# An attention stage on one core: 55 written-out steps become a loop of 12 rounds of four

## The chip, the cores and the metric

The kernel runs on one NeuronCore of a Trainium2 chip. The metric is the device time of one execution in microseconds; each time given for a kernel is the median of several runs. A core has five engines with instruction streams of their own: TensorE (PE, matrix products), VectorE (DVE), ScalarE (ACT), GpSimd (POOL) and SyncE (SP, which issues transfers). Each engine has a sequencer, which reads its instructions, waits on semaphores, computes with registers and branches, and hands the others to the engine proper.

## The reference

Four graph layers over 3125 nodes of 256 features and 50000 edges (source, destination), each added to its input and normalised by rows. The change lies in the third, which runs the attention below twice (l = 0, 1) ahead of a small dense network:

```python
q = (h @ Wq).reshape(n, H, DK)          # H = 8 heads, DK = 32
k = (h @ Wk).reshape(n, H, DK)
v = (h @ Wv).reshape(n, H, DV)
e = jnp.sum(q[dst] * k[src], axis=-1) / np.sqrt(DK)
m = jax.ops.segment_max(e, dst, num_segments=n)
a = jnp.exp(e - m[dst])
z = jax.ops.segment_sum(a, dst, num_segments=n)
alpha = a / (z[dst] + 1e-09)
msg = v[src] * alpha[:, :, None]
agg = jax.ops.segment_sum(msg, dst, num_segments=n).reshape(n, H * DV)
out = agg @ Wo
return _layer_norm(out + h, g, b)
```

Edges are sorted by destination.

## The kernel before

The kernel is a sequence of stages, each with one program for each engine, and a barrier between stages: loading the edges and building tables, aggregate / dense0, aggregate / dense1, then per attention layer project / attend / after_attention, and the last dense stages. The sorting stage ahead of the tables is jumped over when the edges come sorted.

Edges are cut into tiles of 128, paired with the block of 128 nodes ("bin") to which they belong: 416 tile-bin pairs in all (K), in 52 batches (NBATCH) of G = 8. Four slots of buffers (SLOTS) turn by batch.

attend(layer) is a software pipeline over these batches. Each engine has a function step(i, slot), which at index j = 0 to 7 does a part of the work of several batches at once: one-hot matrices of batch i, queries and scores of batch i - 1, the segment maxima and weights of batch i - 2, the messages and sums after that. The order of each engine's work is this written order; engines wait for one another by semaphores that count up, so nearly every wait has a target that grows with the batch (b), the group of four (b * 4 + ...), or the pair (k).

On DVE one batch has, by line: L1726 products of queries and keys (4 times), L1733 sums over a head (4), L1746 and L1748 maxima at the ends of a tile, L1753, L1763, L1768, L1774, L1777, L1780 and L1785 the chain that makes segment maxima, L1793, L1797 and L1803 what they leave to the weights, L1810, L1819 messages (4), L1826 a rescaling of one bin's sum, and L1836 additions to the bins (8). The bin's address in t.acc differs from pair to pair: places(), L625, loads four addresses at once into registers of the sequencer, at j = 0 and at j = 4. PE does the same for the query bins. On PE, L1561 are the queries, L1574, L1579, L1589 and L1591 turn small tiles for the chain of maxima, L1604 sums the messages of a tile. ACT makes one-hots (L1644, L1649), copies and exponentials (L1680 to L1688). SP moves tables and a turned copy of the edge counts in quarters (L1488, L1495, L1508, L1510). POOL gathers rows by index, and its program is written out in every version.

Two helpers drive step over the batches. over_batches writes out the first four steps, makes a hardware loop (Fori) of rounds of four steps, and writes out what is left, with lag more steps for the pipeline's tail; inside the loop the batch is a register expression. each_batch writes out all steps, with numbers throughout. Before the change, attend uses each_batch on PE, ACT, DVE and SP, and the two aggregate stages use over_batches. The dense stages have a like helper, over_bins (its Fori is L83), in rounds of two bins.

Of the kernel before, what the change touches and what calls it, by code (L numbers as in the profile page):

```python
# [31 lines left out]
SLOTS = 4  # L32
NBATCH = -(-(NT + NB - 1) // (G * SLOTS)) * SLOTS
# [24 lines left out]
def over_batches(eng, step, lag=0, last=False):  # L58

    for i in range(SLOTS):
        step(i, i)
    rounds = NBATCH // SLOTS - last
    with eng.Fori(1, rounds) as n:
        for slot in range(SLOTS):
            step(n * SLOTS + slot, slot)
    for i in range(rounds * SLOTS, NBATCH + lag):
        step(i, i % SLOTS)


def each_batch(eng, step, lag=0):

    for i in range(NBATCH + lag):
        step(i, i % SLOTS)


# [1273 lines left out]
def attend(nc, t, d, layer):  # L1351
# [12 lines left out]
    with ExitStack() as ctx:  # L1364
# [91 lines left out]
        def in_loop(i):  # L1456
            return not isinstance(i, int)
# [4 lines left out]
        def has_batch(b):  # L1462
            return in_loop(b) or 0 <= b < NBATCH

        def batch_of(i, j, lag):

            return i + (j - lag) // G

        def place(slot, j, lag):

            n = (slot * G + j - lag) % (SLOTS * G)
            return n // G, n % G

        def quarter(slot):
            first, blocks = QUARTERS[slot]
            return slice(first * P, (first + blocks) * P), blocks

        def count_rows(b, slot):
            return b * (P // SLOTS) + (layer * (NBATCH // SLOTS) * P - slot * (P // SLOTS))

        @block.sync
        def _(sp):
            def load_counts(b, slot):
                if in_loop(b) or b >= 2:
                    sp.wait_ge(wide_ready, b - 1)
                    sp.sem_inc(waited_by_sync, 1)
                cols, blocks = quarter(slot)
                sp.dma_start(counts_in[:, slot % 2, 0:blocks * P], d.edge_counts[bass.ds(count_rows(b, slot), P), cols]  # L1488
                             ).then_inc(counts_loaded[slot % 2], 16)

            def store_counts(b, slot):
                sp.wait_ge(counts_kept, 2 * (b + 1))
                sp.sem_inc(waited_by_sync, 1)
                cols, blocks = quarter(slot)
                sp.dma_start(d.counts_turned[cols, bass.ds(count_rows(b, slot), P)].rearrange("(c p) n -> p c n", p=P),  # L1495
                             counts_out[:, slot % 2, 0:blocks * P].rearrange("p (c n) -> p c n", c=blocks)
                             ).then_inc(counts_stored[slot % 2], 16)

            def step(i, slot):
                if has_batch(i):  # L1500
                    load_counts(i, slot)
                if has_batch(i - 1):
                    store_counts(i - 1, (slot - 1) % SLOTS)
                if not has_batch(i):
                    return
                if in_loop(i) or i >= 2:
                    sp.wait_ge(seg_max_ready, i - 1)
                sp.dma_start(masks[:, slot % 2, :], d.masks[bass.ds(i * G, G), :, :].rearrange("k h n -> (k h) n")  # L1508
                             ).then_inc(fresh_loaded[slot % 2], 16)
                sp.dma_start(links[:, slot % 2, 0:2 * G], d.links[bass.ds(i * 2 * G, 2 * G)].partition_broadcast(H)  # L1510
                             ).then_inc(fresh_loaded[slot % 2], 16)
            each_batch(sp, step, lag=1)
            sp.wait_ge(counts_stored[0], NBATCH // 2 * 16)
            sp.wait_ge(counts_stored[1], NBATCH // 2 * 16)

# [13 lines left out]
        def _(pe):  # L1529
# [77 lines left out]
            def step(i, slot):  # L1607
                for j in range(G):
# [22 lines left out]
                        spread_shrink(i - 2, (slot - 2) % SLOTS)  # L1631
                    if has_pair(s - PART):
                        part(batch_of(i, j, PART), s - PART, *place(slot, j, PART))
            each_batch(pe, step, lag=3)

        @block.scalar
        def _(act):
            def find_onehot(i, k, slot, j):

                half = j // HG  # L1640
                if j % HG == 0 and (in_loop(i) or i >= SLOTS):
                    act.wait_ge(part_done, k + HG - SLOTS * G)
                    act.sem_inc(distance_free, 1)
                act.activation(onehot[:, slot, j, :], t.node[:, :], ACT.Abs, scale=-1.0,  # L1644
                               bias=t.dst_at[:, bass.ds(k, 1)]).then_inc(distance_ready, 1)
                if j % HG == HG - 1:
                    act.wait_ge(distance_ready, k + 1)
                    four = onehot[:, slot, half * HG:(half + 1) * HG, :]
                    act.activation(four, four, ACT.Relu, scale=-1.0, bias=1.0).then_inc(onehot_ready, 1)  # L1649

            def copy_turned(b, half):
                act.wait_ge(onehot_turned, 2 * b + half + 1)
                if in_loop(b) or b >= 1:
                    act.wait_ge(query_done, (b - 1) * G + (half + 1) * HG)
                act.copy(onehot_t[:, half, :, :], turned_bank[:, :].rearrange("p (j n) -> p j n", j=HG)
                         ).then_inc(onehot_t_copied, 1)

            def widen_counts(b, slot):
                act.wait_ge(counts_loaded[slot % 2], (b - slot % 2) * 8 + 16)
                if in_loop(b) or b >= 1:  # L1660
                    act.wait_ge(counts_turned, 2 * b)
                act.sem_inc(waited_by_scalar, 1)
                n = quarter(slot)[1] * P
                act.copy(counts_wide[:, 0:n], counts_in[:, slot % 2, 0:n]).then_inc(wide_ready, 1)

            def keep_counts(b, slot, half):
                act.wait_ge(counts_turned, 2 * b + half + 1)
                if half == 0 and (in_loop(b) or b >= 2):
                    act.wait_ge(counts_stored[slot % 2], (b - slot % 2) * 8)
                act.sem_inc(waited_by_scalar, 1)  # L1670
                blocks = quarter(slot)[1]
                lo, hi = half * HG * P, min(blocks, (half + 1) * HG) * P
                act.copy(counts_out[:, slot % 2, lo:hi], turned_bank[:, 0:hi - lo]).then_inc(counts_kept, 1)

            def find_weights(b, slot):
                par = slot % 2
                act.wait_ge(below_ready, b + 1)
                if in_loop(b) or b >= 1:
                    act.wait_ge(message_ready, b * (G // 2))
                act.activation(weight, below[:, par, :], ACT.Exp, scale=SCALE).then_inc(weight_ready, 1)  # L1680
                z = t.rows[:, slot, :, 0:W].rearrange("p j (h e) -> p j h e", h=H)[:, :, :, DK]
                act.activation(z, below[:, par, :].rearrange("p (j h) -> p j h", j=G), ACT.Exp,  # L1682
                               scale=SCALE).then_inc(weight_ready, 1)
                if in_loop(b) or b >= 1:
                    act.wait_ge(drop_ready, b)
                    if in_loop(b) or b >= 2:
                        act.wait_ge(shrink_used, b - 1)
                    act.activation(shrink[:, :], drop[:, :], ACT.Exp, scale=SCALE).then_inc(shrink_ready, 1)  # L1688

            def step(i, slot):  # L1690
                for j in range(G):
                    if j == 0 and has_batch(i - 1):
                        widen_counts(i - 1, (slot - 1) % SLOTS)
                    if j == 3 and has_batch(i - 1):
                        keep_counts(i - 1, (slot - 1) % SLOTS, 0)
                    if j == 7 and has_batch(i - 1):
                        keep_counts(i - 1, (slot - 1) % SLOTS, 1)
                    if j == 1 and has_batch(i - 1):
                        copy_turned(i - 1, 1)
                    if j == HG + 1 and has_batch(i):  # L1700
                        copy_turned(i, 0)
                    if j == 5 and has_batch(i - 2):
                        find_weights(i - 2, (slot - 2) % SLOTS)
                    if has_batch(i):
                        find_onehot(i, i * G + j, slot, j)
            each_batch(act, step, lag=3)

        @block.vector
        def _(dve):
# [128 lines left out]
            def step(i, slot):  # L1838
                for j in range(G):
# [23 lines left out]
                    if j == 5 and has_batch(i - 2):  # L1863
                        compare(i - 2, slot % 2)
                        if in_loop(i) or i >= 3:
                            find_drop(i - 2)
            each_batch(dve, step, lag=3)


def after_attention(nc, t, d, layer):  # L1870
# [546 lines left out]
```

## Time and profile before

| | |
|---|---|
| median of 3 runs | 3757.65 us (3755.91 to 3762.32) |
| profiled execution, its own time | 3762.32 us |
| its span, first to last instruction | 3760.6 us |
| busy: PE, DVE, ACT, POOL | 80%, 76%, 50%, 47% of the span |
| mean granted clock of TensorE | 0.938 of full speed |

A busy share is that of the whole span; stages differ, so a change in one stage is read from that stage. Times in rows are microseconds from the span's start unless marked ns. A name such as DVEq or PEldq is the sequencer of that engine; its register operations, branches, register loads and waits are not counted as busy time of the engine. "L1726" is line 1726 of the kernel. "issue" as the cause of idle time means that the engine waited for nothing that the profile shows.

### The profile page before, as it was taken

Reading aid. Unit: us, or ns where it says so; the run is one execution under the profiler, and the core shown is the slowest. Engines: PE = TensorE matmul, PEld = TensorE weight load, DVE = VectorE, ACT = ScalarE, POOL = GpSimd, SP = SyncE. Lnnn points to the kernel's source line nnn. Section 1 sums busy time; section 2 is a strip of 40 time slices with the busy share of each in tenths; the row PEclk is TensorE's granted clock in tenths of the full one; section 3 lists DMA queues with packets and bytes.
Section 4 is the critical chain, followed back from the end, with each engine's and each line's share of the span. In section 5 each row is a group of like instructions: output and inputs, shape, how many; then the busy total and the mean of one; then the engine's idle time right before and its main releaser. Section 6 shows DMA issues by size and latency. Waiting matters only on the chain. (4 is left out here: it accounts for less than half of the span.)

```text
span 3760.6 us, 66907 instructions
## 1 busy us (share of the span) xinstructions
PE 3008.2 (80%) x15504; PEld 1987.5 (53%) x15504; DVE 2852.9 (76%) x7298; ACT 1874.3 (50%) x4622; POOL 1761.5 (47%) x1766
## 2 busy tenths in 40 slices
PE   3688888668888877388888888588888888679797
PEld 2344444434444445266656565375656665469644
DVE  5677777667777754639999999828999999832466
ACT  2477777557777753145555554135555555123201
POOL 3577777467777730035555554016555555000000
PEclk8899999889999999689999999689999999789899
DMA  4566766346666640146666665037667776010382
GB/s 133 165 215 216 220 220 213 119 142 219 214 220 216 218 137 1 65 156 201 203 205 203 202 200 146 14 105 213 200 200 202 206 203 201 16 35 18 115 294 91
DMA packets 295656, 617.14 MB, mean 164 GB/s; under 512 B 122977, under 2 KB 175894, under 8 KB 295446
## 3 DMA queue, kind: packets, MB, share of 16 engines
q0 software_dynamic: 119808, 385.20, 35.9%
q1 hardware_dynamic: 172128, 226.38, 17.3%
q10 hardware_dynamic: 3510, 3.20, 0.3%
q8 instruction: 78, 1.28, 0.1%
q14 instruction: 132, 1.08, 0.1%
HBM read 471.75 MB, written 142.88 MB: 163 GB/s over the span
## 5 line engine op out<-in xcount | busy, mean ns | idle before, releaser
L1524 POOL DMA_INDIRECT rows<-dram_kv,src_idx x832 | 786.4, 945 | 712.7 <-PE bank L1604 332.0
L685 POOL DMA_INDIRECT rows<-dram_x_parts,src_idx x832 | 891.8, 1072 | 301.3 <-issue 252.8
L708 PE MATMUL bank<-src_onehot_a,dst_onehot_a 128*128 128x512 fp8e4 (+1 forms) x3640 | 807.0, 357 | 48.6 <-DVE acc L822 48.5
L1604 PE MATMUL bank<-rows,edge_node 128*128 128x264 f32 x1664 | 560.0, 420 | 16.2 <-DVE acc L1836 5.8
L1561 PE MATMUL bank<-queries,node_edge 128*128 x1664 | 514.2, 393 | 27.7 <-issue 14.4
L708 PEld LDWEIGHTS bank<-src_onehot_a,dst_onehot_a 128*128 128x128 bf16 x3640 | 321.9, 98 | 317.2 <-issue 79.8
L822 DVE TENSOR_TENSOR acc<-bank,acc 128x257 f32 (+1 forms) x832 | 351.1, 422 | 172.0 <-PE bank L727 109.2
L803 DVE TENSOR_SCALAR src_onehot_a<-node_halves,slot_half,slot_one 128x1600 uint16<-128x1600 uint16 x520 | 366.6, 706 | 0.0
L1836 DVE TENSOR_TENSOR acc<-bank,acc 128x264 f32 x832 | 348.8, 419 | 4.9 <-PE bank L1604 4.3
L762 ACT CAST row_counts<-bank 128x512 uint16<-128x512 f32 x416 | 240.1, 577 | 220.3 <-PE bank L708 220.2
L1561 PEld LDWEIGHTS bank<-queries,node_edge 128*128 128x128 f32 x1664 | 289.0, 194 | 79.5 <-issue 51.6
L1604 PEld LDWEIGHTS bank<-rows,edge_node 128*128 128x128 f32 x1664 | 269.8, 192 | 97.2 <-DVE rows L1819 50.3
L1726 DVE TENSOR_TENSOR s<-bank,rows 128x512 f32<-128x512 f32 x416 | 281.3, 676 | 39.8 <-DMA rows<-dram_kv,src_idx 37.2
L723 PE MATMUL bank<-rows,onehot_a 128*128 128x257 bf16 (+1 forms) x832 | 228.6, 275 | 103.4 <-DMA rows<-dram_x_parts,src_idx 82.4
L1644 ACT ACTIVATE edge_node<-node,dst_at 128x128 f32<-128x128 f32 x832 | 306.5, 393 | 5.9 <-PEq L105 5.9
L765 ACT ACTIVATE bank<-bank,keep 128x512 f32<-128x512 f32 x416 | 275.4, 662 | 63.0 <-ACT row_counts L762 21.6
L932 PE MATMUL bank<-ident,work 128*128 128x128 f32 x500 | 112.0, 323 | 222.3 <-DVE work L1283 86.6
L750 ACT ACTIVATE onehot_a<-node,dst_at 128x128 bf16<-128x128 f32 x832 | 263.4, 389 | 45.9 <-PE bank L695 45.5
L1819 DVE TENSOR_TENSOR rows<-rows,bank 128x512 f32<-128x512 f32 x416 | 281.5, 677 | 1.2 <-ACT rows L1682 0.6
L1733 DVE TENSOR_REDUCE scores<-s 128x16 f32<-128x512 f32 x416 | 277.1, 666 | 0.3
L813 DVE SCALAR_TENSOR_TENSOR row_counts<-row_counts,keep,bank 128x512 uint16<-128x512 uint16 (+1 forms) x312 | 191.3, 613 | 98.2 <-PE bank L708 78.6
L725 PE MATMUL bank<-rows,onehot_a 128*128 128x256 bf16 x832 | 227.5, 273 | 0.0
(291 smaller groups left out, 4743.6 us busy)
## 6 DMA issues: line engine op xcount, KB each, us to landing
dram_edge_counts<-row_counts SPq DMA_DIRECT2D x104, 800.0 KB
rows<-dram_edge_counts SPq DMA_DIRECT2D x25, 800.0 KB
rows<-dram_counts_turned SPq DMA_DIRECT2D x25, 800.0 KB
counts_in<-dram_edge_counts SPq DMA_DIRECT2D x78, 192.0 KB
dram_counts_turned<-counts_out SPq DMA_DIRECT2D x78, 192.0 KB, 2.3
rows<-dram_x_parts,src_idx POOLq DMA_INDIRECT x832
rows<-dram_kv,src_idx POOLq DMA_INDIRECT x832
dram_kv<-kv_out SPq DMA_DIRECT2D x50, 260.0 KB
```

Of the source, the lines that this page charges most:

```text
L685: pool.indirect_dma_start(t.rows[:, slot, j, 0:3 * width // 2], None, table, bass.IndirectOffsetOnAxis(t.src_i[:, k:k + 1], 0)).then_inc(g ...
L708: mm = pe.matmul(counts(c), dst_onehot[:, ring, n, :], src_onehot[:, ring, n, :].bitcast(F8)[:, edges(c)], start=c in ON_DVE and n == 0, s ...
L803: dve.tensor_scalar(src_onehot[:, ring, n - 1, :], t.halves[:, :], t.slot_half[:, bass.ds(at + (n - 1), 1)], t.slot_one[:, bass.ds(at + (n ...
L822: dve.tensor_tensor(acc, part(j), acc, ALU.add).then_inc(added, 1)
L1524: pool.indirect_dma_start(t.rows[:, slot, j, :], None, d.kv, bass.IndirectOffsetOnAxis(t.src_i[:, k:k + 1], 0)).then_inc(gathered[slot], 16)
L1561: pe.matmul(t.ps[1 + j // 2 % 2][:, j % 2 * D:(j % 2 + 1) * D], onehot_t[:, j // HG, j % HG, :], t.q[:, bass.ds(bin_ * D, D)], start=True, ...
L1604: pe.matmul(t.ps[3 + j % 2][:, 0:W], onehot[:, slot, j, :], t.rows[:, slot, j, 0:W], start=True, stop=True).then_inc(part_done, 1)
L1644: act.activation(onehot[:, slot, j, :], t.node[:, :], ACT.Abs, scale=-1.0, bias=t.dst_at[:, bass.ds(k, 1)]).then_inc(distance_ready, 1)
L1726: dve.tensor_tensor(product[:, :, :], queries, t.rows[:, slot, j:j + 2, 0:D], ALU.mult).then_inc(product_ready, 1)
L1733: dve.tensor_reduce(scores[:, slot % 2, j * H:(j + 2) * H], product[:, :, :].rearrange("p a (h e) -> p (a h) e", h=H), AX_X, ALU.add).then ...
L1819: dve.tensor_tensor(out, values, w.to_broadcast([P, 2, H, DK]), ALU.mult).then_inc(message_ready, 1)
L1836: dve.tensor_tensor(acc, t.ps[3 + j % 2][:, 0:W], acc, ALU.add).then_inc(added, 1)
```

## The change

each_batch goes, and the four engines' programs of attend are driven by over_batches:

```diff
-def each_batch(eng, step, lag=0):
-
-    for i in range(NBATCH + lag):
-        step(i, i % SLOTS)
...
-            each_batch(sp, step, lag=1)
+            over_batches(sp, step, lag=1)
...
-            each_batch(pe, step, lag=3)
+            over_batches(pe, step, lag=3)
...
-            each_batch(act, step, lag=3)
+            over_batches(act, step, lag=3)
...
-            each_batch(dve, step, lag=3)
+            over_batches(dve, step, lag=3)
```

over_batches, as it stands in both versions:

```python
def over_batches(eng, step, lag=0, last=False):
    for i in range(SLOTS):
        step(i, i)
    rounds = NBATCH // SLOTS - last
    with eng.Fori(1, rounds) as n:
        for slot in range(SLOTS):
            step(n * SLOTS + slot, slot)
    for i in range(rounds * SLOTS, NBATCH + lag):
        step(i, i % SLOTS)
```

## Rows read from the trace of the kernel before

**Rows 1.** Busy us (x instructions) by stretch: PE, PEld, DVE, ACT, POOL; clock, DMA, GB/s.
```profile
300.00:600.00 300.00, 265.02 (x1610) 144.50 (x1608) 236.25 (x464) 230.31 (x493) 233.60 (x219) 1.00 0.69 218
1700.00:2300.00 600.00, 507.93 (x2523) 360.33 (x2522) 584.48 (x1643) 310.91 (x824) 344.31 (x365) 1.00 0.69 202
```
**Rows 2.** Waits in attention, 1700 to 2300: us in total, times, longest.
```profile
DVE acc L1826 <- issue: 2.4, 10, 0.6
...
PE bank L1589 <- DVE work L1785: 51.7, 46, 1.5
PE bank L1574 <- DVE laid_out L1753: 23.9, 45, 0.6
```
**Rows 3.** DVE in order of time, one batch of attention: start, duration.
```profile
2000.14 0.67 DVE L1733 TENSOR_REDUCE scores<-s 128x16 f32<-128x512 f32 x1
...
2001.08 0.22 DVE L1763 TENSOR_TENSOR_SCAN chain_max<-links,chain_max,bank 8x16 f32<-8x16 f32 x1
2001.33 0.18 DVE L1768 TENSOR_TENSOR_SCAN full_max<-links,chain_max 8x16 f32<-8x16 f32 x1
2001.44 0.67 DVE L1726 TENSOR_TENSOR s<-bank,rows 128x512 f32<-128x512 f32 x1
2002.03 0.68 DVE L1819 TENSOR_TENSOR rows<-rows,bank 128x512 f32<-128x512 f32 x1
...
2008.10 0.67 DVE L1726 TENSOR_TENSOR s<-bank,rows 128x512 f32<-128x512 f32 x1
2008.87 0.43 DVE L1826 SCALAR_TENSOR_TENSOR acc<-bank,acc 128x264 f32 x1
...
2014.17 0.23 DVE L1763 TENSOR_TENSOR_SCAN chain_max<-links,chain_max,bank 8x16 f32<-8x16 f32 x1
```
**Rows 4.** A fetch queue, 1990 to 2130 (attention), then 280 to 660 (aggregation): packets, MB.
```profile
q14 instruction: 9, 0.07, 0.1%
...
q14 instruction: 2, 0.02, 0.0%
```
**Rows 5.** Sequencer records by line: ns min/median/max, first and last start.
```profile
L818 DVEq ALU_OP  x616: 40/40/58, 172.7 to 1328.6; - x154
...
L625 DVEq FUSED_REGOPS  x242: 46/46/100, 173.8 to 1327.7; - x121
...
L625 DVEq TENSOR_LOAD <-acc_at x91: 339/658/828, 1705.8 to 2296.9; - x91
```
**Rows 6.** DVE in dense1, written out, then looped; records of its Fori.
```profile
1504.03 0.18 DVE L909 BATCH_NORM_AGGREGATE mv<-stats 128x2 f32<-128x6 f32 x1
1504.13 0.39 DVE L1176 TENSOR_TENSOR s<-acc,col_mean 128x256 f32<-128x256 f32 x1
...
1527.77 0.18 DVE L909 BATCH_NORM_AGGREGATE mv<-stats 128x2 f32<-128x6 f32 x1
1528.19 0.42 DVE L1176 TENSOR_TENSOR s<-acc,col_mean 128x256 f32<-128x256 f32 x1 [0.24 <-issue]
...
1530.35 0.18 DVE L909 BATCH_NORM_AGGREGATE mv<-stats 128x2 f32<-128x6 f32 x1
1530.47 0.43 DVE L1176 TENSOR_TENSOR s<-acc,col_mean 128x256 f32<-128x256 f32 x1
...
L83 DVEq FUSED_REGOPS  x90: 62/63/99, 1401.7 to 3743.3; - x90
...
L83 DVEq ALU_OP  x90: 40/40/45, 1408.4 to 3747.4; - x90
L83 DVEq COMPARE_BRANCH  x90: 50/56/63, 1408.5 to 3747.5; - x90
```
**Rows 7.** DVE's waits in the aggregation loop, 300 to 600.
```profile
DVE acc L822 <- issue: 15.7, 42, 0.6
```
**Rows 8.** DVE's jump over the sorting stage, and what follows it.
```profile
L235 DVEq COMPARE_BRANCH  x1: 67/67/67, 9.7 to 9.7; - x1
...
L153 DVEq DRAIN  x1: 52/52/52, 12.8 to 12.8; - x1
```

## The prediction

> **What bounds the kernel now.** I read the page's busy times by engine, then the busy time by stretch, then who waited for whom in the attention stage, then VectorE's (DVE's) instructions in order of time, and last the records of the sequencers (register operations, branches, register loads) and of instruction fetching. The changed steps run in two stretches, one per attention layer. In the middle of the first DVE is busy 584.5 of 600 us, PE 508, ACT 311, POOL 344 [rows 1]; PE's granted clock is 1.00 there. In one such stretch DVE's largest wait is 2.4 us, for "issue", and PE waits for DVE, 76 us of it [rows 2]. So the attention stage is as long as DVE's chain of instructions: one batch of eight tiles takes 13.09 us (the scan of L1763 starts at 2001.08 and again at 2014.17) [rows 3]. Whatever delays DVE there is paid in full; what delays another engine has to use up its slack first.
>
> **What the change does.** It replaces 55 written-out steps per layer by the first four, a loop of 12 rounds of four, and the three of the tail. So 48 batches per layer, 96 in all, run in the loop, on PE, ACT, DVE and SP; POOL stays written out. Work, tiles, semaphores and order are the same, and no wait is added. Three things are new. (1) Numbers that were constants become registers: semaphore targets, and addresses. (2) 12 branches per engine and layer, of which the last falls through: 22 taken ones on each engine. (3) The instructions are fetched once per round or held, where now every one is fetched once.
>
> *Removed:* fetching. In 140 us of attention the queue that serves the engines other than PE brings 9 instruction packets of 0.07 MB [rows 4]; DVE shows no wait of that kind worth naming [rows 2], so I count the saving as nothing.
>
> *Register operations on DVE, how many.* The aggregation stages already run through over_batches. There the sequencer makes one ALU_OP per new target: 616 at L818, that is 7 for each of 88 looped batches with 8 adds, so a number once made is reused but every new one is made; and a FUSED_REGOPS before most register loads, 242 at L625 [rows 5]. Counted through the attention code in the same way, a looped batch adds 8 for the adds (k+1), 4 for the products (k+2), 4 for the scores, 2 for the addresses of the register loads and some 5 others, about 23. Targets like b and b+1 are made once and cost nothing where they are used again.
>
> *What one costs.* In the column-normalising loop of dense1 both forms stand in one trace. From L909 to L1176 takes 0.10 us written out; inside a round, with one FUSED_REGOPS between them, 0.12; across the back edge 0.42, with an ALU_OP, a branch and a FUSED_REGOPS recorded at 40, 56 and 63 ns [rows 6]. So 0.16 us of records make 0.32 us of delay: an operation holds the sequencer for about twice its recorded time, 0.08 us for a 40 ns one.
>
> *Where it shows.* DVE's sequencer runs ahead of its engine, so most of the 23 hide behind instructions of 0.4 to 0.68 us. It cannot run ahead of an instruction that waits for the one before it on DVE. Three times per batch such a short one is followed by an instruction that needs a new target: L1753 then L1733, L1768 then L1726, L1803 then L1726. The second of these pairs stands in [rows 3] (the others are alike): 0.18 us long, and followed after 0.11, so nothing but the pair itself lies between. I take the whole 0.08 three times. From below this is nothing, if the numbers are made earlier. The fourth place is L1826, which needs a register load that DVE's sequencer waits for: it starts 0.77 us after L1726, where the other L1726 of [rows 3] is followed after 0.59, so 0.18 us are lost already. The load's address now needs an operation ahead of it: 0.08 more. The load ahead of L1819 (j = 4) is among the short ones (the loads take 339 to 828 ns [rows 5]) and leaves room; if it also took 0.66, the median, 0.1 to 0.2 would come on top. Sum: 4 x 0.08 = 0.32 us a batch, times 96 = 31 us. From above: in the aggregation loop DVE loses 15.7 us in 300 us to its own sequencer ahead of the adds [rows 7], which at 219/8 = 27.4 batches [rows 1] is 0.57 us a batch, 55 us. I take 0.32, as the places can be named one by one, and keep 0 and 0.57 as ends.
>
> *The branch itself.* A back edge costs 0.32 us by [rows 6], but at the end of a batch DVE has a 0.67 us score [rows 3] and an add ahead of it, so I take 0.2; 22 x 0.2 = 4 us (0 to 7). The Trainium skill (Advanced Engine Details and Errata, section Control Flow Timing) gives about 108 ns for a compare-and-branch, by which 22 of them would be 2.4 us; the trace's own edge is longer.
>
> *Is the loop's head still there?* The aggregation loops fetch next to nothing: 2 packets in 380 us [rows 4], and each edge costs 0.3 us. So their bodies stay held. Their DVE body has 464/27.4 = 17 engine instructions a batch, 68 a round; attention has 1643 in 365/8 = 45.6 batches, 36 a batch, 144 a round [rows 1], with as many sequencer instructions beside them. No loop of this kernel is that long, so the trace doesn't show whether it fits. It shows the price if it doesn't: when DVE jumps over the sorting code, the branch is at 9.7 us and the next instruction at 12.8 [rows 8], 3.1 us, or 2.8 more than a held edge. Against it stand nothing but the unknown size; for it stands that the instructions come in 8 KB packets (0.07 MB in 9 [rows 4]), that a round of attention on DVE needs three or four of these where aggregation needs two or three, and that the fetching runs ahead past the body's end and must put its packet somewhere. I take the miss as the likelier case: 22 x (0.2 + 2.8) = 66 us. Ends: 0 and 70.
>
> The Trainium skill (Runtime: NRT & Kernel Launch, section Instruction fetch mechanics) says that an engine other than TensorE holds 512 instructions, and that a taken branch to a target outside the held window stalls for a fetch. No run here shows that for a loop yet.
>
> *Other engines.* PE gets about 27 register operations a batch (2.4 us by 0.09 us each); its cover is the 92 of 600 us in which it is idle [rows 1] and its wait for L1785 and L1753, 76 us in 46 batches or 1.6 us a batch [rows 2]. If that cover is too thin, scores or maxima reach DVE late. ACT, half idle, makes some 18. SP issues four transfers a batch, each with an address operation now, and has most of 13 us for them. I cost all three at nothing.
>
> **Sum.** 31 + 66 = 97 us. The profiled execution took 3762.32 us (span 3760.6) and would become 3859; it is the slowest of the three runs, and their median, 3757.65, becomes 3855. That is the forecast.
>
> **Rivals.**
> 1. *Held loop.* The body fits, edges cost 0.2: 31 + 4 = 35 us, 3793. For it: every loop in this trace is held. Against it: none is half as long. If only one layer misses, 66/2 + 31 + 2 = 66 us, 3824.
> 2. *All hidden.* The targets are made early enough, edges hide behind the add: 0 to 7 us, 3758 to 3765. For it: within a round of dense1 a register operation shows with 0.02 us (0.12 against 0.10 [rows 6]). Against it: DVE is idle for 2.6% of the time, and has little to hide anything in.
> 3. *Faster.* The register load ahead of L1826 takes 0.34 us (as the shortest do [rows 5]) because its new address operation moves it off whatever lengthens it. Then the 0.18 us lost there vanish; it decides when the load falls below some 0.45 us. Alone, with everything else hidden, that is 96 x 0.18 = 17 us: 3741. Nothing in the trace says why the loads differ, so this stays thin.
> 4. *PE turns late.* With 0.35 us a batch on top for maxima that reach L1793 late: 34 us more, 3890 with the miss, 3827 without.
>
> **Chances.** Miss in both layers 0.45, in one 0.13, held 0.27, PE late 0.05, hidden 0.06, faster 0.04. About 0.2% (7.5 us) is what a measurement of this kernel can tell from no change. Hidden counts as same, with 0.01 of the held case; all above is slower: faster 0.04, same 0.07, slower 0.89. The range runs from 3775 (held, with half of the 0.32) to 3885 (miss, with the upper ends of 0.57 a batch and of the edges), which leaves out hidden, faster and the top of PE late.
>
> **What would show it.** Right: DVE's batch in the middle of a round 0.3 us longer than 13.09, with "issue" ahead of L1733, L1726 and L1826 at the named places; every fourth batch 3 us longer, with fetch packets that keep coming in the loop; DVE's busy share down from 97%. Held: fetch packets vanish in the attention stretches and every fourth batch is 0.2 us longer. Wrong altogether: DVE waits for PE or ACT, or the batch stays at 13.09.

## The result, and the profile after

The changed kernel takes 3890.09 us (median of 4 runs, 3885.94 to 3891.78), the kernel before, run beside it, 3756.78 us: 1.0353 times as long [1.0335, 1.0371], 133 us more. The forecast of 3855 us had the direction and, as the runs below show, the mechanism; the time lies 5 us above the range. The profiled execution has a span of 3887.8 us, 127.2 more than before.

*Where it went.* The scan of the chain of maxima runs once per batch, so the starts of its 51 like instances measure a stage. The records of that line before, one row for each layer (ns min/median/max, first and last start):

```profile
L1763 DVE TENSOR_TENSOR_SCAN chain_max<-links,chain_max,bank x51: 224/225/233, 1685.8 to 2341.2; 8x16 f32<-8x16 f32 x51
...
L1763 DVE TENSOR_TENSOR_SCAN chain_max<-links,chain_max,bank x51: 224/225/235, 2563.0 to 3218.7; 8x16 f32<-8x16 f32 x51
```

The same records after (line numbers are six lower):

```profile
L1757 DVE TENSOR_TENSOR_SCAN chain_max<-links,chain_max,bank x51: 225/225/235, 1685.5 to 2404.0; 8x16 f32<-8x16 f32 x51
...
L1757 DVE TENSOR_TENSOR_SCAN chain_max<-links,chain_max,bank x51: 225/225/234, 2624.4 to 3346.2; 8x16 f32<-8x16 f32 x51
```

That is 655.4 + 655.7 = 1311.1 us before and 718.5 + 721.8 = 1440.3 after: 129.2 us more, so the whole loss lies in the two attention stages. The busy times by stretch, against [rows 1], say on whom it fell:

```profile
300.00:600.00 300.00, 263.94 (x1604) 144.16 (x1603) 235.22 (x462) 229.71 (x492) 233.59 (x219) 1.00 0.69 217
1700.00:2300.00 600.00, 486.82 (x2285) 334.73 (x2284) 541.86 (x1490) 282.04 (x746) 310.91 (x329) 0.97 0.63 182
```

The aggregation stretch is as it was. In attention DVE, busy 584 of 600 us before, is busy 542, and each other engine does less too: nobody took over as the bound. Its waits in that stretch, against [rows 2]:

```profile
DVE s L1720 <- issue: 29.7, 8, 3.9
DVE acc L1820 <- issue: 7.3, 31, 0.4
DVE s L1720 <- PE bank L1555: 6.9, 2, 3.5
DVE work L1740 <- issue: 2.8, 3, 0.9
```

L1720 is the product that opens a round. Ten back edges (the taken branches from a round's end to its start) fall into the stretch; at eight of them DVE waits for "issue", at two the profile names PE's bank, 36.6 us in all. The three waits at L1740 come some 10 us behind a back edge. PE's waits for DVE in the same stretch:

```profile
PE bank L1583 <- DVE work L1779: 39.1, 42, 1.0
PE bank L1598 <- DVE acc L1830: 33.9, 10, 3.6
PE bank L1568 <- DVE laid_out L1747: 19.3, 33, 0.6
```

For the maxima (first and third row) PE waits no longer than it did, 51.7 and 23.9 us in [rows 2]; the second row, one wait for each edge, was 1.2 us in three waits before.

One back edge in DVE's order of time:

```profile
1746.20 0.41 DVE L1830 TENSOR_TENSOR acc<-bank,acc 128x264 f32 x1
1750.39 0.69 DVE L1720 TENSOR_TENSOR s<-bank,rows 128x512 f32<-128x512 f32 x1 [3.79 <-issue]
```

The sequencers' records of the loop itself, for the same edge:

```profile
L65 ACTq COMPARE_BRANCH  x1: 45/45/45, 1745.6 to 1745.6; - x1
...
L65 ACTq FUSED_REGOPS  x1: 73/73/73, 1745.8 to 1745.8; - x1
...
L65 DVEq COMPARE_BRANCH  x1: 56/56/56, 1746.0 to 1746.0; - x1
...
L65 DVEq FUSED_REGOPS  x1: 92/92/92, 1750.1 to 1750.1; - x1
```

ACT's next instruction follows its branch after 0.2 us, DVE's after 4.1. All 22 edges of DVE lie between 3.83 and 4.24 us, 4.03 in the mean. The queue of fetch packets, 1990 to 2130, brings more than before (9 packets in [rows 4]), though the code is a loop now:

```profile
q14 instruction: 12, 0.10, 0.2%
```

A batch inside a round, against [rows 3]:

```profile
2016.92 0.17 DVE L1747 TENSOR_TENSOR laid_out<-own_pair,ends 64x16 f32<-64x16 f32 x1
2017.09 0.69 DVE L1727 TENSOR_REDUCE scores<-s 128x16 f32<-128x512 f32 x1
...
2018.03 0.23 DVE L1757 TENSOR_TENSOR_SCAN chain_max<-links,chain_max,bank 8x16 f32<-8x16 f32 x1
2018.29 0.18 DVE L1762 TENSOR_TENSOR_SCAN full_max<-links,chain_max 8x16 f32<-8x16 f32 x1
2018.46 0.69 DVE L1720 TENSOR_TENSOR s<-bank,rows 128x512 f32<-128x512 f32 x1
...
2022.52 0.15 DVE L1797 TENSOR_TENSOR drop<-bank,first_max 1x8 f32<-1x8 f32 x1
2022.68 0.69 DVE L1720 TENSOR_TENSOR s<-bank,rows 128x512 f32<-128x512 f32 x1
...
2025.26 0.67 DVE L1720 TENSOR_TENSOR s<-bank,rows 128x512 f32<-128x512 f32 x1
2026.11 0.43 DVE L1820 SCALAR_TENSOR_TENSOR acc<-bank,acc 128x264 f32 x1 [0.19 <-issue]
...
2031.51 0.23 DVE L1757 TENSOR_TENSOR_SCAN chain_max<-links,chain_max,bank 8x16 f32<-8x16 f32 x1
```

And the rows of the kernel before for the first and third pair:

```profile
2000.05 0.17 DVE L1753 TENSOR_TENSOR laid_out<-own_pair,ends 64x16 f32<-64x16 f32 x1
...
2005.47 0.15 DVE L1803 TENSOR_TENSOR drop<-bank,first_max 1x8 f32<-1x8 f32 x1
2005.56 0.69 DVE L1726 TENSOR_TENSOR s<-bank,rows 128x512 f32<-128x512 f32 x1
```

The batch takes 13.48 us (2018.03 to 2031.51) where it took 13.09. From start to start the four pairs that the prediction names went from 0.09 to 0.17, 0.11 to 0.17, 0.09 to 0.16 and 0.77 to 0.85 us: 0.29 of the 0.39.

### The profile page after: what moved, and what is told of

Same layout as the page of the kernel before. It is cut to its first block and busy times, and to the rows that moved or that the text cites. A ratio compares the mean times of both kernels' runs of the same rounds, so it can differ in the third digit from the quotient of the medians.

```text
span 3887.8 us, 72004 instructions
## 1 busy us (share of the span) xinstructions
PE 3064.0 (79%) x15504; PEld 2002.7 (52%) x15505; DVE 2879.3 (74%) x7298; ACT 1877.0 (48%) x4622; POOL 1761.1 (45%) x1766
## 5 line engine op out<-in xcount | busy, mean ns | idle before, releaser
L1598 PE MATMUL bank<-rows,edge_node 128*128 128x264 f32 x1664 | 583.3, 435 | 87.8 <-DVE acc L1830 83.3
L1555 PE MATMUL bank<-queries,node_edge 128*128 x1664 | 535.8, 406 | 43.7 <-DVE s L1720 33.2
L1720 DVE TENSOR_TENSOR s<-bank,rows 128x512 f32<-128x512 f32 x416 | 284.7, 684 | 120.1 <-issue 73.5
L1598 PEld LDWEIGHTS bank<-rows,edge_node 128*128 128x128 f32 x1664 | 277.6, 197 | 176.6 <-DVE acc L1830 121.9
L1667 ACT CAST counts_out<-bank 128x512 uint16<-128x512 f32 x208 | 99.5, 479 | 287.7 <-PE bank L1545 287.7
```

What stands on the lines that cost most here:

```text
L1555: pe.matmul(t.ps[1 + j // 2 % 2][:, j % 2 * D:(j % 2 + 1) * D], onehot_t[:, j // HG, j % HG, :], t.q[:, bass.ds(bin_ * D, D)], start=True, ...
L1598: pe.matmul(t.ps[3 + j % 2][:, 0:W], onehot[:, slot, j, :], t.rows[:, slot, j, 0:W], start=True, stop=True).then_inc(part_done, 1)
L1720: dve.tensor_tensor(product[:, :, :], queries, t.rows[:, slot, j:j + 2, 0:D], ALU.mult).then_inc(product_ready, 1)
```

## The experiments

All but the two in dense1 are timed against the kernel before, on the same chip.

**Whose loop costs it.** Two kernels. One is the changed kernel with DVE written out again:

```diff
-            over_batches(dve, step, lag=3)
+            each_batch(dve, step, lag=3)
```

> PE, ACT and SP run through the loop, DVE is written out again. If all of the 133 us are DVE's own (register operations and back edges on its sequencer), the time goes back to that of before, 3757 us within 8. If the loops of PE, ACT or SP are late at their own back edges or by their register operations, part of the 133 us stays: 10 us or more above 3757.

The other is the kernel before with DVE alone looped:

```diff
-            each_batch(dve, step, lag=3)
+            over_batches(dve, step, lag=3)
```

> The other half: only DVE runs through the loop. DVE's own cost alone gives 3890 us within 8, as in the full change. If the loops of the other engines add to it, it is lower than 3890 by what they add.

Measured: 3751.11 us (ratio 0.9983 [0.9974, 0.9993]) with DVE written out, 3892.97 us (1.0357 [1.0334, 1.0379]) with DVE alone looped. So the loss is DVE's own; the loops of PE, ACT and SP cost nothing and may give 6 us. Their rounds are held: in the run with DVE written out, TensorE's rounds have 597 records (weight loads and matmuls included), ACT's 171 and SP's 63, and a branch is followed within 0.17 to 0.28 us.

**Is it the place of the round in the instruction memory?** Dummy increments of a semaphore that nobody reads, ahead of DVE's loop in the first layer, move all its later code, both loops with it. Nothing in the loop changes. The first of two runs, the other has 24 in place of 56:

```diff
+            if layer == 0:
+                for _ in range(56):
+                    dve.sem_inc(pad, 1)
```

> The full change, with 56 semaphore increments that nothing waits for ahead of DVE's loop in the first layer; they move both loops of DVE by 56 instructions. In the changed kernel's trace each round of 323 DVE instructions brings fetch packets at instructions 2, 14, 51, 188 and 307: the body begins 48 instructions ahead of a block's end and reaches 19 instructions into a fourth block of 128. Moved by 56 it has 120 in its first block and ends in its third. If the 3.75 us of each back edge are a fetch of a body that is one block too long, 22 of them fall to some 0.3 us each: 3890 - 76 = 3814 us, and the fetch packets of the loop vanish. If the edge is long for another reason (the length of the body, the register set-up of a round, other engines), it stays at 3890.

> The control to the one with 56: 24 such increments, after which the body still reaches into a fourth block (24 + 128 + 128 + 43). If what matters is the block that the body ends in, this stays at 3890 us within 8, with 22 long edges. If the increments themselves, or any shift of the code, change the edge, it falls here too.

With 56: 3792.83 us (1.0096 [1.0079, 1.0113]). With 24: 3891.1 us (1.0353 [1.0336, 1.0371]). In the run with 56, DVE's largest waits in 1700 to 2300:

```profile
DVE acc L1824 <- issue: 12.3, 44, 0.4
DVE scores L1731 <- issue: 0.4, 1, 0.4
```

its fetch packets in 1990 to 2130:

```profile
q14 instruction: 1, 0.01, 0.0%
```

and its scans:

```profile
L1761 DVE TENSOR_TENSOR_SCAN chain_max<-links,chain_max,bank x51: 224/225/233, 1682.7 to 2360.3; 8x16 f32<-8x16 f32 x51
...
L1761 DVE TENSOR_TENSOR_SCAN chain_max<-links,chain_max,bank x51: 225/225/235, 2578.4 to 3254.2; 8x16 f32<-8x16 f32 x51
```

The wait at the round's first product is gone, and so are DVE's packets; its edges take 0.29 to 0.32 us. The stages take 677.6 + 675.8 = 1353.4 us: 42.3 above before is what registers and held edges cost, 86.9 below the changed kernel is what 22 misses (edges at which the round's start must be fetched) add, 3.95 us each. The sequencer's records agree: 22 x (4.03 - 0.29) = 82 us, and the waits at L1740, which this run does not have, are 5.6 us over both layers.

By the medians the same two steps are 35 and 97 us (4.4 a miss). What lies outside the scans took 2449.5, 2447.5 and 2437.3 us in the profiles of before, after and this run. In the run with 136 increments, further down, it took 2438.2, with the edges as long as in the changed kernel, so these 10 us don't belong to the edges; why they differ is open.

**Fewer edges.** DVE in rounds of eight batches, so that five edges per layer are taken and not eleven:

```diff
+    with eng.Fori(0, (NBATCH - SLOTS) // 8) as n:
+        for i in range(8):
+            step(n * 8 + SLOTS + i, i % SLOTS)
...
-            over_batches(dve, step, lag=3)
+            over_eights(dve, step, lag=3)
```

> DVE alone gets rounds of eight batches (the other engines keep four): some 646 instructions a round, which cannot be held, but 5 taken back edges a layer instead of 11. If each edge costs a fetch of 4.45 us (the 98 us between the full change and the one that is held, over 22), 12 edges fewer take 53 us off: 3837. If the cost belongs to the length of what is fetched, so to the instructions rather than the edges, it stays near 3890.

Measured: 3827.41 us (1.0183 [1.0166, 1.02]), 63 us less for twelve edges fewer. That is 5.2 us an edge by the medians (by the scans 51 us, 4.25 an edge), where 53 us were expected. The loss goes with the number of edges.

**What does an edge cost with the transfers quiet, and with them busy?** In the kernel before, dummy increments lengthen two loops of DVE in dense1: one to rounds of 185 instructions, one to rounds of 425. Almost no transfers run beside them. (The increments themselves make its time, 4224.89 us, no measure.)

```diff
             def finish_rows(b, par):
+                if not isinstance(b, int):
+                    for _ in range(200):
+                        dve.sem_inc(pad, 1)
```

> The price of a back edge by itself, where next to no transfers run: the kernel before, with semaphore increments that nothing waits for inside two loops of DVE in dense1. The normalising loop (rounds of 25 instructions, 0.3 us from its branch to the next instruction) gets 400 a round and so spans at least four blocks of 128 instructions; the loop over rows (46 a round) gets 160 and spans at most three. If a body that is too long is fetched anew, the first has 3 us from each taken branch to the next instruction, as the jump over the sorting stage has, and the second stays at 0.3 us. If the busy transfer queues are what made it 3.7 to 4.2 in attention, it is no more than 3.1 here; if the round's length alone did, it is 3.7 to 4.2 here too. If long rounds are not fetched anew, both stay at 0.3.

The branch and the next instruction of the loop's head, one edge of the short round, then one of the long round:

```profile
L83 DVEq COMPARE_BRANCH  x1: 56/56/56, 1433.7 to 1433.7; - x1
L83 DVEq MOVE  x1: 36/36/36, 1434.0 to 1434.0; - x1
...
L83 DVEq COMPARE_BRANCH  x1: 72/72/72, 1702.0 to 1702.0; - x1
L83 DVEq MOVE  x1: 36/36/36, 1705.0 to 1705.0; - x1
```

All short rounds: 0.31 to 0.35 us; all eight long ones: 2.74 to 3.00 us. Then the same kernel, with two copies of 2.7 MB kept in flight by GpSimd during the long rounds:

```diff
+            for k in range(32):
+                if k >= 2:
+                    pool.wait_ge(moved[k % 2], k // 2 * 16)
+                pool.dma_start(d.copies[k % 2, :, :], wide).then_inc(moved[k % 2], 16)
```

> The kernel before with the same dummy increments in the two written loops of VectorE in the first dense layer as in the earlier run (its own time means nothing for that), and beside the loop of 425-instruction rounds GpSimd now keeps two copies of 2.7 MB each from the input to a scratch array in flight, so that the DMA engines are about as busy as in the attention stage. Without these copies the taken back edge took 2.74 to 3.00 us. Theory (the fetch packet waits behind the other transfers, which is why the edge takes 3.6 to 4.3 us in the attention stage): it now takes 3.5 us or more. Rival (the difference is the place of the target in its block or the size of the body, not the traffic): it stays at 2.7 to 3.0 us.

An edge while the copies run, and one after they ended, in one execution:

```profile
L83 DVEq COMPARE_BRANCH  x1: 63/63/63, 1810.8 to 1810.8; - x1
L83 DVEq MOVE  x1: 36/36/36, 1817.8 to 1817.8; - x1
...
L83 DVEq COMPARE_BRANCH  x1: 63/63/63, 1910.4 to 1910.4; - x1
L83 DVEq MOVE  x1: 36/36/36, 1913.3 to 1913.3; - x1
```

The busy times of two stretches around these edges (clock, DMA share and GB/s last):

```profile
1808.00:1820.00 12.00, 0.00 (x0) 0.00 (x0) 2.15 (x7) 0.29 (x1) 0.70 (x1) 0.50 1.00 323
1905.00:1920.00 15.00, 0.00 (x0) 0.00 (x0) 2.15 (x7) 0.29 (x1) 0.00 (x0) 0.50 0.03 10
```

The five edges beside the copies took 5.5 to 7.1 us, the three behind them 2.8 to 3.0: same code, same place, other transfers. (This run's own time, 4248.01 us, is again no measure.) At attention's DMA share of 0.63 the edge is in between, 4.1 us in the rows above.

The traces' records of single packets show where the time goes. In the quiet long rounds the fetch packet starts 0.98 to 1.20 us after the branch, at the changed kernel's edges 1.8 to 2.4, beside the copies 3.6 to 5.3. The packet itself takes 0.3 to 0.9 us, and from its end to the next instruction it is 1.2 to 1.6 us at all 35 of these edges. So the fetch packet waits for its turn among the other transfers; the rest of the edge stays the same.

**How large is a block, and how many are held?** A round on DVE is 323 records long, from one branch to the next. With 24 increments, most rounds of the first layer start fetches at about records 2, 14, 28, 155 and 284: behind the first two, one block every 127 to 129 records. Both shifts so far fit two pictures: blocks of 128 of which a round may touch three, and two blocks of 256. In either, a round that is missed with 24 and held with 56 begins in the first 32 places of a block with 56, and so at place 80 to 111 with 136. Two blocks of 256 hold a round of 323 that begins at place 189 or before (512 - 323), three of 128 one that begins at 61 or before (384 - 323). So a run with 136 tells them apart:

```diff
-                for _ in range(56):
+                for _ in range(136):
```

> The changed kernel with 136 dummy semaphore increments ahead of VectorE's loop in the first attention layer, where the earlier runs had 56 (back edge held, 3793 us) and 24 (missed, 3891 us). Two pictures explain both of those. Theory: instructions are held in blocks of 128 (8 KB, the size of the packets in the fetch queue), and a round is held while it touches three of them; with 136, the round of 323 instructions stands 80 further on than with 56, so it touches four again: 3891 us, long edges, about 12 fetch packets in 140 us of attention. Rival: two blocks of 256 are held, as the Trainium skill says (Runtime: NRT & Kernel Launch, section Instruction fetch mechanics); the round, 80 further on, still lies in two of them: 3793 us, edges of 0.2 us, no packets.

Measured: 3881.43 us (1.0327 [1.0309, 1.0345]). DVE's largest waits in 1700 to 2300 are those of the changed kernel again:

```profile
DVE s L1724 <- issue: 25.9, 7, 3.9
DVE s L1724 <- PE bank L1556: 10.4, 5, 3.4
```

and so are the fetch packets in 1990 to 2130:

```profile
q14 instruction: 12, 0.10, 0.2%
```

Of the two, the picture of 128 stands: what is held goes by blocks of 128 instructions, and this round stays only while it touches three of them. The Trainium skill (Runtime: NRT & Kernel Launch, section Instruction fetch mechanics) says blocks of 256, two of them held, and that a taken branch to a target outside them stalls for a fetch. The trace agrees on the stall, 3.83 to 4.24 us; by two blocks of 256 the shift of 136 would have been held too (3793 us), and it was not (3881.43).

**The register load ahead of the rescaling.** In [rows 3] 0.18 us are lost ahead of L1826. In the kernel before, the load of j = 0 is moved ahead of that j's product:

```diff
+                    if j == 0 and has_pair(s - SUM):
+                        at_four = places(nc, mybir.EngineType.DVE, t.acc_at, s - SUM, 4, (NB - 1) * W)
                     if j % 2 == 0 and has_pair(s - PRODUCT):
                         multiply(batch_of(i, j, PRODUCT), s - PRODUCT, *place(slot, j, PRODUCT))
-                    if j % 4 == 0 and has_pair(s - SUM):
+                    if j == 4 and has_pair(s - SUM):
```

> The kernel before (all written out), with the register load for the first four bin addresses of a batch put ahead of the product of j = 0 on DVE, where its sequencer waits for the score anyway. If the 0.18 us lost ahead of the rescaling are the wait for that load, L1726 is followed after 0.6 instead of 0.77 us, some 102 times: 17 us less, 3740. If the load is late there for another reason, or delays the product by as much, no change: 3757.

Measured: 3736.35 us (0.9944 [0.9928, 0.9961]), faster than both kernels. In DVE's order of time the rescaling now follows its product after 0.60 us, without a gap:

```profile
2010.09 0.67 DVE L1726 TENSOR_TENSOR s<-bank,rows 128x512 f32<-128x512 f32 x1
2010.69 0.41 DVE L1826 SCALAR_TENSOR_TENSOR acc<-bank,acc 128x264 f32 x1
```

and DVE's register loads, whose median was 658 ns [rows 5], have one of 344:

```profile
L625 DVEq TENSOR_LOAD <-acc_at x92: 339/344/681, 1704.9 to 2294.6; - x92
```

The same edit in the looped kernel shifted by 56:

> The same move in the loop whose body is held (56 increments ahead of it, 3793). There 1.01 us lie between the product and the rescaling by the median, 0.4 more than the product itself takes. If the load and its address operation make that, 0.35 us a batch go, some 100 times: 3758, and the loop is as fast as the kernel before. If the load only moves the wait to the product, 3793 within 8.

Measured: 3791.01 us (1.0095 [1.0078, 1.0112]), no gain. The wait has changed its place, from the rescaling to the product behind the load, in half of the batches. One such place in order of time:

```profile
1851.09 0.41 DVE L1834 TENSOR_TENSOR acc<-bank,acc 128x264 f32 x1
1852.23 0.69 DVE L1724 TENSOR_TENSOR s<-bank,rows 128x512 f32<-128x512 f32 x1 [0.73 <-issue]
```

and DVE's largest wait in 1700 to 2300:

```profile
DVE s L1724 <- issue: 10.6, 22, 0.8
```

22 waits with 10.6 us stand in 600 us where 44 with 12.3 us stood. The load beside this one took 0.67 us; why a load takes 0.34 in one batch and 0.67 in the next is open.

**The two gains together.** PE, ACT and SP looped, DVE written out with the early load, so the edit above and this one:

```diff
-            each_batch(pe, step, lag=3)
+            over_batches(pe, step, lag=3)
```

(and likewise for ACT and SP).

> TensorE, ScalarE and SyncE loop over their batches as in the change, VectorE stays written out, and VectorE's register load of the accumulators' places stands one pair earlier, as in the run that moved it in the kernel before. Theory (the cost of the change is VectorE's round being fetched anew, plus its register operations; the other engines' loops are free or a little better, measured as 0.9983 alone; the early load is worth 0.9944 alone): the two add, 0.9983 x 0.9944 = 0.9927, so about 3731 us. Rival (the other engines' loops gained only what the load's stall also gives, so they overlap): 3736 us, no better than the early load alone.

Measured: 3738.34 us (0.9947 [0.9934, 0.9961]). The loops of the other engines add nothing to the early load; the kernel before with that one load moved is as fast, and both beat the two kernels of this case.

## Why the prediction was wrong

The step that failed is the price of a missed back edge: "It shows the price if it doesn't: when DVE jumps over the sorting code, the branch is at 9.7 us and the next instruction at 12.8, 3.1 us, or 2.8 more than a held edge", with "Ends: 0 and 70" for all 22. That price was about right for a fetch with quiet transfers, as they are at that jump (DMA share 0.01): the long rounds of dense1 gave 2.74 to 3.00 us, 2.4 to 2.7 more than the short ones. In attention the packet waits behind the gathers and the other transfers, and a miss adds 3.95 us by the scans: 87 us where 22 x 2.8 = 62 were summed.

By the profiles, 127.2 us came where 97 were summed, 30 more: 25 of them are the fetch, 7 the register operations and held edges, and what lies outside the scans gave 2 back. (By the medians a miss adds 4.4 us, and 35 us separate forecast and result.) No bound of the range allowed for a fetch that queues, so the upper end of 3885 was too low.

The other steps:

- *DVE sets the length of attention.* Right; DVE's loop alone gives the whole loss, 3892.97 us.
- *The head of the loop isn't held.* Right, and along the reason given, that a round needs more packets than stay: it touches four where three are held. That it did so was in part luck, as nothing in the prediction tells where in a block the round begins: 56 increments decide it, and by the picture of 128 a round of 323 is held from 62 of the 128 places, about half of them.
- *Register operations, 0.32 us a batch.* Right in place: the four pairs grew by 0.08, 0.06, 0.07 and 0.08 us, 0.29 together. A batch grew by 0.39 us, and where the other 0.10 went was not traced. With held edges the stages grew by 42.3 us by the scans and 35 by the medians, where 31 + 4 were summed.
- *The fetching that the change removes counts as nothing.* Right; with DVE's misses, it rises.
- *Other engines cost nothing.* Right: 0.9983 with those loops alone, all of them held.
- *What would show it.* DVE's busy share fell to 90% and fetch packets went on. "Issue" stands ahead of the rescaling, as named; ahead of the other three pairs the profile names no wait worth showing, and the delay is seen from start to start alone. The edges, 4.1 us in the rows, were longer than the 3 named.

Of the rivals, the held loop (3793 us) is what the shift by 56 made: 3792.83 us. PE turning late has the time that came, 3890 (its terms add up to 3889), but not its cause: with PE written out and DVE alone looped it is 3892.97 us, PE still waited for DVE's maxima, 39.1 and 19.3 us, and from 1700 to 2300 DVE waited for PE only at the edges. Hidden is excluded by the four pairs. The shorter register load was worth 21 us in the written-out kernel, close to the 17 worked out, but through its place, not through an address operation: in the changed kernel's loop L1820 still follows its product after 0.85 us.

## What to carry to other kernels

On the engine that sets the time, count the instructions of a loop's round, sequencer's ones included, before a written-out body is looped: a round that no longer fits what is held pays a fetch at each back edge, and whether it fits can hang on where the code happens to begin. Price that fetch in the traffic of its own stage, not from a jump that ran while the transfers were quiet. An engine with slack can be looped for nothing while its round is held, as the rounds of PE, ACT and SP were here; what a missed edge does to such an engine no run shows. A register load belongs far enough ahead of its use that nothing short stands behind it.

## What the runs showed of the hardware

- The changed kernel and its three shifts fit DVE's instructions being held in blocks of 128, one packet of 8 KB each (12 with 0.10 MB). A round of 323 that touches four is fetched anew each time, at some five packets a round; shifted so that it touches three, it is held. On DVE, rounds of 185 were held, rounds of 425 were not. On TensorE, rounds of 597 were held.
- A taken branch of DVE to a block that is not held: 2.74 to 3.00 us with idle transfers, 3.83 to 4.24 in the attention of the changed kernel (DMA share 0.63; 2.79 to 4.74 over all kernels whose edges missed there), 5.5 to 7.1 with the DMA engines full (share 1.00, 323 GB/s). A held one: 0.2 to 0.35 us. What grows is the time until the fetch packet starts: 1.0 to 1.2, 1.8 to 2.4 and 3.6 to 5.3 us after the branch.
- 56 semaphore increments that do nothing made the changed kernel 97 us faster.
- PE's granted clock in attention went from 1.00 to 0.97 with the ten waits of up to 3.6 us at the edges: behind nine of them it fell to the lower of its two levels, 1.2 GHz (0.50 from 1752.3 to 1755.6), and came back. In the run with 56 increments it is 1.00.
